# A demodulation table built in two portions, weights' low parts placed in the first steps, output weights first in the load queue

**Profiler page.** The page is one execution under the profiler, slowest core; times in us unless marked ns, Lnnn a source line. Parts: engine busy times, 40 slices in busy tenths (PEclk is TensorE's granted clock), DMA queues, the critical chain, the costliest instruction groups (busy, mean ns, idle before and its releaser), DMA issues.

```text
span 1831.3 us, 62542 instructions
## 1 busy us (share of the span) xinstructions
PE 1718.0 (94%) x24806; PEld 1439.5 (79%) x24806; DVE 1545.9 (84%) x4182; ACT 1198.5 (65%) x2418; POOL 1173.0 (64%) x903
## 2 busy tenths in 40 slices
PE   4789999999999999999999999999999999999752
PEld 3568888888888888888888888888888888888641
DVE  5567799888989998889989988899899888998744
ACT  2456677777667777776676777676777777667431
POOL 0345557776777677767776777677767776776433
PEclk8899999999999999999999999999999999999875
DMA  4001222222222221222122212221222122212221
GB/s 150 15 9 29 42 49 49 49 55 59 48 46 53 59 49 45 53 59 49 45 56 56 52 42 55 56 52 45 55 54 55 43 52 55 55 47 50 55 54 44
DMA packets 341245, 93.63 MB, mean 51 GB/s; under 512 B 278289, under 2 KB 338097, under 8 KB 341169
## 3 DMA queue, kind: packets, MB, share of 16 engines
q1 hardware_dynamic: 338096, 82.04, 20.6%
q0 software_dynamic: 3072, 10.52, 2.1%
HBM read 58.95 MB, written 33.55 MB: 51 GB/s over the span
## 4 chain that ended last, share of the span: by engine, by line
PE 88%; DVE 5%; ACT 2%; POOL 1%; DMA 1%; issue 1%; SPq 1%; POOLq 0%; ACTq 0%; DVEq 0%
PE pa L442 29%; PE pb L421 7%; PE pa L449 6%; PE ps L645 6%; PE ps L487 6%; PE ps L472 5%; PE ps L479 4%; PE pc L542 4%; PE pc L622 3%; PE pa L421 3%; PE ps L557 3%; PE pb L433 3%; PE ps L489 2%; PE pb L551 2%; PE pb L428 2%; PE pc L568 1%
## 5 line engine op out<-in xcount | busy, mean ns | idle before, releaser
L1131 POOL TENSOR_TENSOR rn<-nrg,mhalf 128x16 f32<-128x16 f32 x64 | 186.6, 2915 | 160.6 <-DVE nrg L1037 160.6
L1117 POOL TENSOR_TENSOR rn<-nrg,mhalf 128x16 f32<-128x16 f32 x64 | 193.2, 3018 | 119.5 <-DVE nrg L970 119.4
L442 PE MATMUL pa<-wv,y 128*128 128x512 f32 x768 | 209.6, 409 | 0.0
L442 PE MATMUL pa<-wq,xnTs 128*128 128x512 f32 x768 | 205.1, 411 | 0.3 <-ACT kcat L703 0.3
L442 PE MATMUL pa<-wk,y 128*128 128x512 f32 x768 | 194.3, 402 | 0.9 <-ACT qn L722 0.9
L442 PEld LDWEIGHTS pa<-wq,xnTs 128*128 128x128 f32 x768 | 139.3, 191 | 51.8 <-issue 23.5
L442 PEld LDWEIGHTS pa<-wk,y 128*128 128x128 f32 x768 | 139.3, 188 | 30.9 <-ACT qn L722 1.7
L1111 POOL TENSOR_TENSOR pr<-pr,rden 128x1056 f32<-128x1056 f32 x64 | 124.7, 1949 | 54.5 <-DVE rden L943 51.8
L442 PEld LDWEIGHTS pa<-wv,y 128*128 128x128 f32 x768 | 135.4, 189 | 23.2
L1006 DVE TENSOR_TENSOR qn<-qn,rn 128x1024 f32<-128x1024 f32 x64 | 112.7, 1762 | 15.6 <-POOL rn L1117 15.0
L1092 POOL TENSOR_TENSOR kn<-kn,rn 128x1024 f32<-128x1024 f32 x64 | 122.0, 1905 | 5.0
(11 more groups left out here) (216 smaller groups left out, 4863.3 us busy)
## 6 DMA issues: line engine op xcount, KB each, us to landing
xT<-in_xT SPq DMA_DIRECT2D x64, 128.0 KB
x<-in_x SPq DMA_DIRECT2D x64, 128.0 KB, 2.1
kxdr<-kxn SPq DMA_DIRECT2D x64, 128.0 KB, 1.7
x1d<-x SPq DMA_DIRECT2D x64, 128.0 KB, 1.8
vm<-kxdr SPq DMA_DIRECT2D x128, 64.0 KB
odr<-o SPq DMA_DIRECT2D x256, 32.0 KB
on<-odr SPq DMA_DIRECT2D x64, 128.0 KB
xb<-x1d SPq DMA_DIRECT2D x64, 128.0 KB, 2.2
```

Of the source, the lines that this page charges most:

```text
L442: last = mm(bank, part(lhs(a_, k)), part(rhs(b_, k)), start=(n == 0), stop=(n == 3 * CK - 1))
L1117: g.tensor_tensor(rn[:, 0, :], nrg[:, 0, :], mhalf[:, :], ALU.pow).then_inc(S("q_rsqrt"), 1)
L1131: g.tensor_tensor(rn[:, 1, :], nrg[:, 1, :], mhalf[:, :], ALU.pow).then_inc(S("k_rsqrt"), 1)
```

**Old kernel.**

| | before |
|---|---|
| median of three runs | 1834.32 us (1833.01 to 1835.15) |
| profiled execution | 1833.11 us, span 1831.3 us |
| TensorE (PE) busy | 1718.0 us, 94% |
| VectorE (DVE) busy | 1545.9 us, 84% |
| ScalarE (ACT) busy | 1198.5 us, 65% |
| GpSimd (POOL) busy | 1173.0 us, 64% |
| PE's part of the chain that ended last | 88% |
| first matmul of step 0 starts at | 39.75 us |

**Task.**

```
styles = w @ (affine_w * gain).T + affine_b
ws = weight[None, :, :] * styles[:, None, :]
dcoefs = rsqrt(sum(ws * ws, axis=2) + 1e-08)
y = einsum('blc,oc->blo', x * styles[:, None, :], weight) * dcoefs[:, None, :]
...
q = layernorm(y) @ Wq
k, v = split(y @ Wkv)
...
return out @ Wout
```

**Modification.** The load of the output weights `wout` moves from the "late" group to a group of its own, ahead of Wk, Wv and Wq; the null products wait for that group alone, and for the late group TensorE waits behind them. ScalarE writes the high parts in the order wk, wq, wv. VectorE refines the first third of `dem` ahead of step 0 and the other two thirds (layers two and three) at the start of its step 2. The low part of wk comes behind `xm` of step 0, that of wq at the end of `yT` of step 0, that of wv behind the low part of y in step 1. TensorE waits at the start of step 1 for two low parts, and at the start of step 2 for three.

```diff
-        LOADS = {"cond_in": 8, "small_in": 7, "wk_in": 1, "wv_in": 1, "wq_in": 1, "late_in": 7}
+        LOADS = {"cond_in": 8, "small_in": 7, "wk_in": 1, "wv_in": 1, "wq_in": 1, "late_in": 6, "wout_in": 1}
...
+            ld("wout_in", wout[:, :, :], A["L0_attn_Wout"].rearrange("(r p) n -> p r n", p=P))
             ld("wk_in", raw_w["wk"], in_chunks("Wk"))
             ld("wv_in", raw_w["wv"], in_chunks("Wv"))
             ld("wq_in", raw_w["wq"], in_chunks("L0_attn_Wq"))
-            ld("late_in", wout[:, :, :], A["L0_attn_Wout"].rearrange("(r p) n -> p r n", p=P))
...
             pe.wait_ge(S("nvbd_done"), 4 * HP + 1)
-            loaded(pe, "late_in")
+            loaded(pe, "wout_in")
             for s in range(BT):
...
             last.then_inc(S("nullw_mm"), 1)
+            loaded(pe, "late_in")
...
+                if live(i, 1) and isinstance(i, int) and i <= 2:
+                    pe.wait_ge(S("low_parts"), i + 1)
...
-            for w, n in ((wk, "wk"), (wv, "wv"), (wq, "wq")):
+            for w, n in ((wk, "wk"), (wq, "wq"), (wv, "wv")):
...
-            link(v.reciprocal(dem[:, :, :, :], drt))
-            link(v.tensor_tensor(dnw, dem[:, :, :, :], dem[:, :, :, :], ALU.mult))
-            link(v.tensor_tensor(dnw, dnw, dsq, ALU.mult))
-            link(v.tensor_scalar(dnw, dnw, -0.5, 1.5, ALU.mult, ALU.add))
-            v.tensor_tensor(dem[:, :, :, :], dem[:, :, :, :], dnw, ALU.mult)
-
-            for n, (w, name) in enumerate(((wk, "wk"), (wv, "wv"), (wq, "wq"))):
-                dve.wait_ge(S("high_parts"), n + 1)
-                ins = v.tensor_tensor(part(w[:, 1, :, :]), raw_w[name], w[:, 0, :, :], ALU.subtract)
-                ins.then_inc(S("low_parts"), 1)
-            dve.wait_ge(S("low_parts"), 3)
+            def demodulation(ms, tmp):
+
+                link(v.reciprocal(dem[:, ms, :, :], drt[:, ms, :, :]))
+                link(v.tensor_tensor(tmp, dem[:, ms, :, :], dem[:, ms, :, :], ALU.mult))
+                link(v.tensor_tensor(tmp, tmp, dsq[:, ms, :, :], ALU.mult))
+                link(v.tensor_scalar(tmp, tmp, -0.5, 1.5, ALU.mult, ALU.add))
+                link(v.tensor_tensor(dem[:, ms, :, :], dem[:, ms, :, :], tmp, ALU.mult))
+
+            def low_part(n, w, name):
+
+                dve.wait_ge(S("high_parts"), n)
+                v.tensor_tensor(part(w[:, 1, :, :]), raw_w[name], w[:, 0, :, :], ALU.subtract).then_inc(S("low_parts"), 1)
+
+            demodulation(slice(0, 1), dnw[:, 0:1, :, :])
...
             def step(i, p):
                 t1, t2, t3, t4, t5, t6, t7, t8, t9, t10, t11 = (i - n for n in range(1, 12))
 
+                if isinstance(i, int) and i == 2:
+                    demodulation(slice(1, 3), zn[:, :, :].rearrange("p m (k n) -> p m k n", k=CK))
...
                     modulate(xm, xT[:, p, :, :], sty[:, 0, :, :], i).then_inc(S("xm_done"), 1)
+                    if isinstance(i, int) and i == 0:
+                        low_part(1, wk, "wk")
...
                                     ALU.subtract).then_inc(S("yT_low"), 1)
+                    if isinstance(i, int) and i == 1:
+                        low_part(3, wv, "wv")
...
                     v.tensor_scalar(yT[:, :, :, :], yT[:, :, :, :], -CLAMP, None, ALU.max).then_inc(S("yT_done"), 1)
+                    if isinstance(i, int) and i == 0:
+                        low_part(2, wq, "wq")
```

**Effect.** Change in run time: -0.38%.

The changed kernel takes 1827.02 us (median of six runs, 1825.71 to 1828.78) against 1834.13 us (six runs): 7.1 us less, ratio 0.9962 with a 95% interval of 0.9949 to 0.9975. The profiled execution took 1825.86 us with a span of 1824.0 us; TensorE is busy for 1717.4 us, 94%, as before.

A forecast was written before the change was run, and what follows sets the result against it. The loop was taken as bound by TensorE, so that the end keeps what the start gains: 11.1 us gained, less 1.5 for wq's low part and 2.5 for the table's two thirds, net 7.1, so 1827.3 us, range 1824.8 to 1830.3.

The forecast's parts named there:

- The first matmul goes at 29.5 us: Step 0: VectorE has `xm` ready near 27.5 us, null products end near 28.6, their copy lets the matmul go 10.2 us earlier.
- its group shrinks by 0.9: First matmul group of step 0: without the long idle TensorE's clock stays up, and the 2.05 us group shrinks by some 0.9.
- Both reasons: Start of step 0: null products can start at 21.6 us without the 2.84 us wait; without long idle the clock stays up.
- a third of the table: VectorE's setup ahead of step 0: only a third of the demodulation table remains, put at 2.8 us.
- wk's low part fits under the first matmul: Step 0, VectorE: wk's low part, about 2.28 us, runs under the first matmul.
- wq's costs 1.5 us: wq's low part holds up the layernorm statistics, which had 0.78 us of idle: 1.5 of 2.28 us lost.
- wv's nothing: Step 1, VectorE: wv's low part fits into the 2.96 us of idle ahead of the next `yT`.
- The two thirds of the table in step 2 cost 2.5 us: Start of step 2: 5.6 us ahead of statistics and `xn`; the sum of q's squares, with 2.86 us idle, starts 2.5 later.
- Net 7.1 us, 1827.3: Whole kernel: 11.1 us gained at the start, less 1.5 and 2.5, gives 7.1 us less and 1827.3 us.
- Slower, if none of the moved work finds idle: Setup to step 2: 12.4 us paid against 10.2 gained, clock low as before, 1836.5 us; slower given chance 0.02.

**Why the prediction held, and where a term was off.**

The main cause: the kernel is faster because VectorE's setup no longer holds the first matmul. Before, `xm` of tile 0 (its input times its styles) stood on VectorE behind the whole demodulation table and the low parts of three weights, 2.28 us each, and TensorE waited for it until 39.75 us; after the change the matmul starts at 29.37. The loop is bound by TensorE, which is 89% of the chain that ended last, and it keeps whatever lead it is given. The lead is how much earlier the layernorm statistics of a tile start than in the kernel before: 6.34 us at tile 10 and still 6.34 at tile 63. Of these, 4.3 hang on the low parts: with them put back ahead of step 0 alone, the lead was 2.07 us and the kernel took 1830.84 us. The earlier load of the output weights is needed too, since the first matmul also waits for the products of null values and output weights, the second chain: with it undone alone the lead was 3.92 us (1830.63 us), made alone in the kernel before it gave 1833.74 us against 1833.80, nothing.

Point by point:

- *The first matmul goes at 29.5 us, 10.2 earlier, and its group shrinks by 0.9, together 11.1.* It went at 29.37, 10.4 earlier; the group took 1.13 us instead of 2.05; VectorE's next operation, `yT`, followed 11.3 us earlier (30.54 against 41.84). Both reasons show: the null products start behind the products of the squares at 21.45 us and run in 7.09 at a granted clock of 1.00, and the 0.82 us of idle behind them left the clock up. With the low parts or the whole table back in the setup, TensorE idled 6.17 or 4.51 us there, and the group took 2.05 us. One size was off without effect: a third of the table was put at 2.8 us and took 3.46, so `xm` was ready at 27.85 us and not 27.5, still ahead of the copy of the null products (28.70 to 29.27).
- *wk's low part fits under the first matmul, wq's costs 1.5 us, wv's nothing.* wk's ended at 30.05 us, before the matmuls' end at 30.50. The lead at the statistics of tile 0 is 9.96 us, so wq's took 1.3. wv's ran inside the idle ahead of the next `yT`, where the lead was still 9.9 (40.46 against 50.37).
- *The two thirds of the table in step 2 cost 2.5 us, by which the sum of q's squares starts later.* This term was too small: with the block left out the lead in the loop was 10.28 us instead of 6.34, so it costs 3.9. That sum's lead is indeed 2.5 us smaller, 7.36 (57.88 - 50.52) after the 9.91 at `yT` of tile 1, but only by coincidence: with the block left out it still was 8.79, so the block moved the sum by 1.4, and the rest was lost ahead of it, where the projection of q took 5.46 us at a granted clock of 0.50 instead of 4.23 at 0.69. And the price did not end there. I had followed one wait and left out what the delay moves behind it. ScalarE squares k only when VectorE has taken q's norm, 1.2 us later than without the block, so TensorE waits 2.56 us instead of 1.65 before the next product of `xm`; the projection of v behind it meets the low clock (4.60 us instead of 3.04, granted clock 0.64 instead of 1.00); and `yT` of tile 2 then comes so late that its clip lies beside GpSimd's scaling of k and takes 2.01 us instead of 0.29. These are 1.2, 1.6 and 1.7 us, of which some 0.6 were back by tile 5.
- *Net 7.1 us, 1827.3.* (1834.32 less 7.1 is 1827.2.) The loop shows 11.3 - 1.3 - 3.6 = 6.4 (the 3.6 are the lead of 9.9 at `yT` of tile 1 less the 6.34 of the loop). The medians differ by 7.1 all the same: the profiled pair gains another 1.0 us in the drain behind the loop (1831.3 - 1824.0 = 7.3 over the span), where the granted clock changes level several times in either profile. What makes this 1.0 is not shown, and the runs of one kernel lie 1.9 to 5.7 us apart. That the time came out at 1827.02 is thus partly luck; the mechanism accounts for 6.4 of the 7.1.
- *Slower, if none of the moved work finds idle.* It did not happen: of the three low parts only wq's was paid, 1.3 of its 2.28 us, and of the two thirds of the table 3.9 of 6.0 us.

What I had not weighed is that the split of the table, which the change names first, is worth little. With the whole table back ahead of step 0 alone, the kernel took 1828.41 us with a lead of 5.49: the split brings 0.85 us of lead in these profiles (2.6 us by the medians, each against the kernel before, whose intervals overlap), since the reciprocal and its corrections are paid in step 2 instead.

**What to carry to other kernels.**

Ahead of a long loop that one engine bounds, the start is the later of several chains; shorten all that come close, and expect from one alone no more than its distance to the next: here the load order alone gave nothing, and the rest without it a lead of 3.9 us of 6.3. Work that is taken out of a setup is free only where its engine sat idle in the early steps, so look up that idle, one block at a time: a low part of 2.3 us fitted into 2.96 us of idle, the 6.0 us of the table's two thirds into 2.86 did not. The price of a late block is to be followed beyond the first instruction that it delays, to what that one releases on the other engines, and the lead is best read at one event of a tile deep in the loop.

**What the runs showed of the hardware.**

TensorE's work behind longer idle ran at the lower clock. The null products after 1.86 us of idle ran in 7.07 us at 1.00; in the kernel before, after 2.84 us, they ran at 0.50 from 24.4 to 27.8 us and then at 1.00, and took 8.71. In the run with the low parts back, the window of the 2.05 us group that follows 6.17 us of idle reads:

```profile
35.00:37.10 2.10, 2.05 (x8) 1.78 (x8) 0.00 (x0) 0.00 (x0) 0.00 (x0) 0.50 0.21 62
```

0.50 and 1.00 are the lower and the higher of the two levels, 1.2 and 2.4 GHz. The fall can come behind the first work after the idle: in the changed kernel the group after 2.56 us of idle still took 1.16 us, and the projection of v behind it met 0.50 from 55.7 to 57.5 us. The Trainium skill ("TensorE: Matmul & The Clock Gate", section "What's actually happening") says that the throttled level is the default and that activity releases it; the rows of the null products agree, 0.50 after the idle and 1.00 behind unbroken work.

An elementwise operation of VectorE with one source, the last clip of `yT` (128x256 f32), took 0.29 us alone and 2.01 when it began 0.04 us after GpSimd's multiplication of k (60.82 us, 1.90 long); it ended 0.15 us behind that one. The seven profiles have 448 of these clips. Sixteen took 1.87 to 2.01 us, and these are all that began during a multiplication of k; each ended 0.14 to 0.16 us behind it, also in the kernel before:

```profile
106.77 2.00 POOL L1092 TENSOR_TENSOR kn<-kn,rn 128x1024 f32<-128x1024 f32 x1
...
107.04 1.87 DVE L1060 TENSOR_SCALAR yT<-yT 128x256 f32<-128x256 f32 x1
```

Another 417 ran beside a different operation of GpSimd, its power of 128x16 norms (2.9 us), and took 0.29 to 0.30. The Trainium skill ("SBUF — State Buffer", section "SBUF: two separate sides") says that VectorE, in its two-port modes or with two inputs in SBUF, and GpSimd share a pair of ports, which the first to start holds for its whole instruction while the other blocks. The sixteen agree with that, the 417 do not: GpSimd's power had started first and did not hold them. So the long clip goes with the multiplication of k in every case; no run took that away, and that the ports are the reason is argued and not shown.

The reciprocal is dear: 1.75 us for 256 columns, 3.35 for 512, 4.95 for 768, where a product of two tables took 0.42 for 256. Over half of the table's time on VectorE is this one instruction.
